# Attention on one core: the lone key tile and the partial sums of four chunks handled side by side, the value matrix moved to the adding stage, the loads issued with the last scores

### Which function is being tuned?

```python
q = jnp.einsum('bsd,ed->bse', input, Wq)
k = jnp.einsum('bsd,ed->bse', input, Wk)
v = jnp.einsum('bsd,ed->bse', input, Wv)
scores = jnp.einsum('bqe,bke->bqk', q, k) / D
attn = jax.nn.softmax(scores, axis=2)
return jnp.einsum('bqk,bke->bqe', attn, v)      # added to the stream: t = t + ...
```

### What was edited?

The attention phase gets six groups (UNITS) of four key tiles per chunk. The probabilities of the 25th tile go to a buffer of their own (`lone`), and are weighed for the whole image in `add_up`, in two passes over the chunks (four, then three), each chunk on 32 columns of the array, into the bank in which the partial sums of the same chunks are added. The combining matrix is now the identity; the result has 32 rows, and the value matrix is applied in the adding stage. The ring's items are dealt out by `due(slot)`: the two passes of image b - 1 in slots 1 and 5, then 175 maxima and the turn over slots 9 to 168 of 175. The loads of image b + 2 are issued in parts as soon as the scores have last read the buffer. Image 0 waits for its own loads alone. In the adding stage the inverse sums are split into three 2-byte parts and spread by one 2-byte product; ScalarE moves the spread values out of PSUM. (`link` waits for each operation of VectorE before the next.)

```diff
-ATTN_COLS = dict(wq=P, wk=P, combine=C + 1, combine_last=C + 1, ident=P, ones=P)
+ATTN_COLS = dict(wq=P, wk=P, combine=C, wv=P, wv_last=P, ident=P, ones=P)
...
-    UNITS = -(-KT // SIDE)
+    UNITS = (KT - 1) // SIDE
+    LONE = KT - 1
-    ITEMS = MAXES + 1 + NCH
+    PASSES = ((0, 4), (4, 3))
+    FIRST_MAX = len(PASSES)
+    ITEMS = FIRST_MAX + MAXES + 1
-    LATE = 12
+    LATE, LAST = 9, 168
+    EARLY = (NCH - 1) * CH
-        probs = ph.sb("probs", [P, 2, 4, 2, CH])
+        probs = ph.sb("probs", [P, 4, 2, CH])
+        lone = [ph.sb(f"lone{u}", [P, NCH, CH]) for u in range(2)]
-        result = ph.sb("result", [C + 1, T])
+        result = ph.sb("result", [P, len(PASSES), CH])
...
+        def due(slot):
+            if slot < 1:
+                return 0
+            if slot < 5:
+                return 1
+            return FIRST_MAX + max(0, min(MAXES + 1, (slot - LATE + 1) * (MAXES + 1) // (LAST - LATE)))
...
             def store(b):
-                sp.dma_start(out_d[bass.ds(b, 1)].rearrange("o c t -> (o c) t"), result[:, :]).then_inc(stored, 16)
+                for a, (first, n) in enumerate(PASSES):
+                    for i in range(n):
+                        c = first + i
+                        sp.dma_start(out_d[b, :, c * CH:(c + 1) * CH], result[C * i:C * i + C, a, :]).then_inc(stored, 16)
-            def body(b, u, more):
-                if more:
-                    rows(b + 1, 1 - u)
-                if not (isinstance(b, int) and b + 2 >= B):
-                    sp.wait_ge(sums_moved, b * NCH + NCH)
-                    load(b + 2, u)
-                if more and not first_image(b):
-                    sp.wait_ge(ring_used, b * ITEMS + 2 * ITEMS + RING)
-                    store(b - 1)
+            def body(b, more):
+                if b > 0:
+                    if more:
+                        sp.wait_ge(combined, b * len(PASSES))
+                        load_values(b + 1)
+                    sp.wait_ge(ring_used, ring_index(b, FIRST_MAX) + RING)
+                    store(b - 1)
+                if b + 2 < B:
+                    sp.wait_ge(scores_ready, b * STEPS + (NCH - 1) * PAIRS)
+                    load_queries(b + 2, slice(0, EARLY))
+                if more:
+                    rows(b + 1)
+                if b + 2 < B:
+                    sp.wait_ge(scores_ready, (b + 1) * STEPS)
+                    load_keys(b + 2)
+                    load_queries(b + 2, slice(EARLY, T))
...
-                pe.matmul(ring_bank(j)[0:C + 1, 0:CH], combine[:, :], sums[u][:, c * CH:(c + 1) * CH], start=True, stop=True).then_inc(combined, 1)
+                for k in range(n):
+                    c = first + k
+                    pe.matmul(ring_bank(i)[C * k:C * k + C, 0:CH], cst[:, at["combine"]], sums[b % 2][:, c * CH:(c + 1) * CH], start=True, stop=False)
+                for k in range(n):
+                    mm = pe.matmul(ring_bank(i)[C * k:C * k + C, 0:CH], values[b % 2][:, LONE, :], lone[b % 2][:, first + k, :], start=False, stop=True)
+                mm.then_inc(combined, 1)
...
-                    for j in range(SIDE):
-                        if SIDE * v + j >= LATE:
-                            item(b, u, SIDE * v + j - LATE, more)
+                    for j in range(max(SIDE, len(ahead))):
+                        for n in range(due(slot - 1), due(slot)):
+                            item(b, n, more)
                         for s, k in ahead[j:j + 1]:
-                            score(b, u, s, k)
-                    weigh(b, u, v)
+                            score(b, s, k)
+                        slot += 1
+                    weigh(b, v)
...
@@ adding stage, TensorE and ScalarE
-            for g in range(G):
-                for half, (first, n) in enumerate(HALVES):
-                    for c in range(first, first + n):
-                        mm = pe.matmul(PS[:, c, 0:CH], pick[:, g, :], row[:, c * CH:(c + 1) * CH], start=True, stop=True)
+            def project(n):
+                for k in range(PAIR):
+                    pe.matmul(PS[:, 4 * (n % 2) + k, 0:CH], wv[:, :], Vf[:, c * CH:(c + 1) * CH], start=True, stop=True)
+            def spread_inverse(n):
+                for k in range(PAIR):
+                    mm = pe.matmul(PS[:, 4 * (n % 2) + PAIR + k, 0:CH], pick16[:, g * P:(g + 1) * P], row[:, c * CH:(c + 1) * CH], start=True, stop=True)
+            for n in range(WORK):
+                act.activation(kept[:, n % 2], PS[:, base:base + PAIR, 0:CH], ACT.Copy).then_inc(moved, 1)
@@ adding stage, VectorE
-                    dve.tensor_tensor(v, v, PS[:, first:first + n, 0:CH], ALU.mult).then_inc(scaled, 1)
+            link(dve.reciprocal(inv[:, :], total[:, :]))
+            for a in range(PARTS_OF):
+                link(dve.tensor_copy(inv_part[:, a, :], inv[:, :]))
+                if a + 1 < PARTS_OF:
+                    link(dve.tensor_tensor(inv[:, :], inv[:, :], inv_part[:, a, :], ALU.subtract))
+                dve.tensor_tensor(v, PS[:, base:base + PAIR, 0:CH], kept[:, n % 2], ALU.mult).then_inc(scaled, 1)
```

More of the change, by code:

```diff
@@ L878, in phase_attn @@
         stored = ph.sem("stored")
-        LOADED = 16 * 2
+        LOADED = 16 * 3
         block = ph.block()
         def steps(v):
-            c, m = v // UNITS, v % UNITS
-            return [c * PAIRS + p for p in range(2 * m, min(2 * m + 2, PAIRS))]
+            c, m = divmod(v, UNITS)
+            return [c * PAIRS + p for p in (2 * m, 2 * m + 1)] + [c * PAIRS + PAIRS - 1] * (m == UNITS - 1)
         def tiles(s):
@@ L889, in tiles, with ring_index, ring_bank @@
             return range(2 * p, min(2 * p + 2, KT))
[L891 to L900, removed]
+        def ring_index(b, j):
+            return (b + 1) * ITEMS + j
+        def ring_bank(i):
+            return PS[:, RING_BANK + i % RING, :]
+        def due(slot):
[4 more added lines that the diff above has]
+            return FIRST_MAX + max(0, min(MAXES + 1, (slot - LATE + 1) * (MAXES + 1) // (LAST - LATE)))
@@ L910, in rows, with load_queries, load_keys, load_values @@
-            def rows(b, u):
+            def load_queries(b, cols):
+                sp.dma_start(queries[b % 2][0:PARTS, cols], queries_d[b, :, cols]).then_inc(loaded[b % 2], 16)
+            def load_keys(b):
+                sp.dma_start(keys[b % 2][0:PARTS, 0:T], keys_d[b]).then_inc(loaded[b % 2], 16)
+            def load_values(b):
+                sp.dma_start(values[b % 2][:, :, :].rearrange("p k v -> p (k v)"), values_d[b]).then_inc(values_loaded[b % 2], 16)
+            def rows(b):
                 sp.wait_ge(neg_split, b + 1)
@@ L929, in _ @@
+            load_keys(0)
+            load_queries(0, slice(0, EARLY))
+            load_queries(0, slice(EARLY, T))
             sp.dma_start(cst[:, :], const).then_inc(fixed_loaded, 16)
             sp.dma_start(sigma[:, :], sigma_d).then_inc(fixed_loaded, 16)
[L931 to L938, removed]
@@ L939, in _ @@
-            sp.wait_ge(stored, 16 * B)
+            load_values(0)
+            load_keys(1)
+            load_queries(1, slice(0, EARLY))
+            load_queries(1, slice(EARLY, T))
+            load_values(1)
+            rows(0)
+            for b in range(B):
+                body(b, b < B - 1)
+            sp.wait_ge(ring_used, ring_index(B - 1, 2 * len(PASSES)) + RING)
+            store(B - 1)
+            sp.wait_ge(stored, 16 * NCH * B)
         @block.tensor
         def _(pe):
-            def ring_free(b, j):
-                pe.wait_ge(ring_used, b * ITEMS + j + 1)
@@ L977, in score, with turn @@
-            def score(b, u, s, k):
+                    pe.wait_ge(loaded[b % 2], (b // 2 + 1) * LOADED)
+                pe.wait_ge(ring_used, i + 1)
+                pe.matmul(ring_bank(i)[:, 0:CH], queries[b % 2][0:PARTS, n // NCH * P:(n // NCH + 1) * P],
+                          keys[b % 2][0:PARTS, n % NCH * CH:(n % NCH + 1) * CH], start=True, stop=True).then_inc(max_ready, 1)
+            def turn(b, i):
+                pe.wait_ge(ring_used, i + 1)
+                pe.wait_ge(neg_ready, b + 1)
+                pe.transpose(ring_bank(i)[0:KT, 0:P], neg[:, :], cst[:, at["ident"]]).then_inc(neg_turned, 1)
@@ new lines, in add_up @@
+            def add_up(b, a, i):
+                first, n = PASSES[a]
+                pe.wait_ge(ring_used, i + 1)
+                pe.wait_ge(sums_moved, b * NCH + first + n)
+                pe.wait_ge(probs_ready, b * STEPS + (first + n) * PAIRS)
+                for k in range(n):
[4 more added lines that the diff above has]
+                mm.then_inc(combined, 1)
@@ L978, in score, with item @@
+            def item(b, j, more):
+                i = ring_index(b, j)
+                if j < FIRST_MAX:
+                    if b > 0:
+                        add_up(b - 1, j, i)
+                elif more and j < FIRST_MAX + MAXES:
+                    largest(b + 1, j - FIRST_MAX, i)
+                elif more:
+                    turn(b + 1, i)
```

(168 more changed lines are left out.)

132 lines of the change are left out of this document (46 added, 86 removed).

### What does the profiler show before the change?

The page is one execution under the profiler, slowest core; times in us unless marked ns, Lnnn a source line. Parts: engine busy times, 40 slices in busy tenths (PEclk is TensorE's granted clock), DMA queues, the critical chain, the costliest instruction groups (busy, mean ns, idle before and its releaser), DMA issues. The chain is left out here.

```text
span 5801.2 us, 106293 instructions
## 1 busy us (share of the span) xinstructions
PE 4889.6 (84%) x43569; PEld 2162.7 (37%) x43569; DVE 4334.7 (75%) x7002; ACT 2949.2 (51%) x4614; POOL 343.3 (6%) x162
## 2 busy tenths in 40 slices
PE   3767757773999999999999996877999999999677
PEld 2454444631233332333333221323444444444323
DVE  7887785454888887888888771685888888888477
ACT  1233325351176666666666664315666666666220
POOL 0222220000000000000000002000000000000100
PEclk7878888997699999999999998888999999999879
DMA  1000000017000000000000102442111111110545
GB/s 52 2 2 2 2 2 24 23 46 190 15 12 15 15 15 24 20 15 15 15 15 15 29 7 60 117 107 81 41 35 29 41 35 29 41 35 18 127 114 134
DMA packets 92458, 234.56 MB, mean 40 GB/s; under 512 B 36736, under 2 KB 69504, under 8 KB 84608
## 3 DMA queue, kind: packets, MB, share of 16 engines
q1 hardware_dynamic: 91088, 221.38, 15.3%
q10 hardware_dynamic: 912, 6.69, 0.5%
HBM read 147.39 MB, written 80.41 MB: 39 GB/s over the span
## 5 line engine op out<-in xcount | busy, mean ns | idle before, releaser
L1050 DVE TENSOR_REDUCE attn_block_max<-PS 128x1 f32<-128x448 f32 x2800 | 1549.3, 617 | 325.6 <-PE PS L952 321.3
L1036 ACT ACTIVATE attn_probs<-PS,attn_sigma 128x896 f32<-128x896 f32 (+1 forms) x1456 | 1347.3, 975 | 635.9 <-PE PS L983 635.8
L952 PE MATMUL PS<-attn_keys,attn_queries 96*128 96x448 f16 x2800 | 1011.0, 368 | 76.4 <-DMA attn_queries<-queries_d 63.1
L983 PE MATMUL PS<-attn_queries,attn_keys 98*128 98x448 f16 x2800 | 952.6, 355 | 27.9 <-ACT attn_probs L1036 24.1
L997 PE MATMUL PS<-attn_probs,attn_values 128*32 128x448 f32 x5600 | 750.3, 552 | 2.3 <-ACT attn_probs L1036 2.3
L952 PEld LDWEIGHTS PS<-attn_keys,attn_queries 96*128 96x128 f16 x2800 | 272.9, 97 | 909.4 <-DVE attn_block_max L1050 710.9
L2426 DVE TENSOR_TENSOR mamba_mix<-mamba_ex,mamba_gs 128x896 f32<-128x896 f32 x448 | 486.2, 1085 | 18.0 <-DVE mamba_xs L2405 10.6
L2209 ACT ACTIVATE mamba_ex<-PS 128x448 f32<-128x448 f32 x896 | 438.0, 541 | 113.2 <-PE PS L2060 112.0
L983 PEld LDWEIGHTS PS<-attn_queries,attn_keys 98*128 98x128 f16 x2800 | 260.0, 98 | 260.7 <-ACT attn_probs L1036 128.5
L2072 PE MATMUL PS<-mamba_mix,mamba_xe 128*32 128x112 f32 x7168 | 269.5, 264 | 50.2 <-DVE mamba_mix L2426 45.4
L640 DVE TENSOR_TENSOR ffn_xe<-ffn_rep,PS 128x896 f32<-128x896 f32 x224 | 240.0, 1084 | 61.9 <-PE PS L427 57.7
(11 more groups left out here) (301 smaller groups left out, 7168.9 us busy)
## 6 DMA issues: line engine op xcount, KB each, us to landing
ffn_rep<-tokens_d SPq DMA_DIRECT2D x224, 224.0 KB, 4.5
mamba_taps<-tokens_d SPq DMA_DIRECT2D x64, 392.0 KB, 6.9
tokens_d<-N SPq DMA_DIRECT2D x12, 1568.0 KB, 5.1
out_d<-mamba_out SPq DMA_DIRECT2D x32, 392.0 KB
mamba_add_val<-out_d SPq DMA_DIRECT2D x16, 784.0 KB, 34.4
attn_keys<-keys_d SPq DMA_DIRECT2D x16, 588.0 KB, 5.3
attn_queries<-queries_d SPq DMA_DIRECT2D x16, 588.0 KB, 7.2
sums_d<-attn_result SPq DMA_DIRECT2D x16, 404.2 KB
```

The costliest lines, as they stand in the source:

```text
L952: pe.matmul(ring_bank(n)[:, 0:CH], queries[u][0:PARTS, n // NCH * P:(n // NCH + 1) * P], keys[u][0:PARTS, n % NCH * CH:(n % NCH + 1) * CH] ...
L983: mm = pe.matmul(PS[:, 2 * ((s + u) % 2) + k % 2, 0:CH], keys[u][:, k * P:(k + 1) * P], queries[u][:, s // PAIRS * CH:(s // PAIRS + 1) * C ...
L1036: act.activation(probs[:, (c + u) % 2, p % 4, 0:n, :], PS[:, bank:bank + n, 0:CH], ACT.Exp, scale=sigma[:, 0:1]).then_inc(probs_ready, 1)
L1050: dve.tensor_reduce(block_max[:, n // NCH, n % NCH:n % NCH + 1], ring_bank(n)[:, 0:CH], AX.X, ALU.max).then_inc(ring_used, 1)
```

### What were the times without the change?

| what | value |
|---|---|
| time, median of 3 runs | 5801.15 us (5791.68 to 5807.18) |
| time of the profiled execution | 5802.97 us |
| its span | 5801.2 us, mean granted clock 0.922 |
| TensorE busy in the span | 4889.6 us (84%) |
| VectorE busy | 4334.7 us (75%) |
| ScalarE busy | 2949.2 us (51%) |
| 2,800 reductions to maxima (L1050) | 1549.3 us busy, 617 ns each |
| 5,600 passes of `weigh` (L997) | 750.3 us busy, 552 ns each |
| first maximum to last move of the sums | 1458.6 to 3554.6 us |

### What was predicted before the run?

TensorE was taken to set the attention phase's pace, VectorE only a little behind. Fifteen images save 120 us, start 8, last image and tail 7, adding stage 0: 5801 - 135 = 5666, stated as 5660 us, range 5615 to 5705.

### Did it help?

Run time went down by 1.2%.

The kernel after takes 5733.01 us (median of 4 runs, 5721.14 to 5737.98) against 5802.28 us for the kernel before (4 runs, 5791.68 to 5807.18): a ratio of 0.9878, with a 95% interval of 0.9865 to 0.989. It is faster, by 69 us, where 141 were forecast, and lies above the range of 5615 to 5705 us. The profiled spans are 5734.7 and 5801.2 us, 66.5 us apart.

A forecast was written before the change was run, and what follows sets the result against it.

The forecast's parts named there:

- about 8 us of TensorE's work: Attention phase, per image: lone tiles and combining products fall from near 11.5 us to near 3.6 us of TensorE time.
- the forecast's 117: Attention phase: one image takes about 117 instead of 125 us, so fifteen images give 120 us.
- a group of four key tiles with its maxima: Attention phase: near 4.5 maxima per group instead of 4; 2.52 us becomes about 2.65 where VectorE limits.
- the stretch of the maxima at 103 us: Attention phase, per image: 39 groups of about 2.65 us take 103 us.
- the forecast's 0.56: VectorE's maxima: three pipelined reductions take 1.69 us, 0.56 us each.
- such a wait, 0.31 us: VectorE in the attention phase: idle 0.31 us before three pipelined reductions.
- the ring might hide the reductions altogether: Attention phase: the ring of three banks hides the reductions, a little more gain, so 5660 instead of 5666 us.
- the way to a slower kernel: Denser work lowers the granted clock to 0.90: sixteen images grow 13 us each, ending near 5870 us; slower, chance 0.03.
- The adding stage: Four-byte spreading products traded for value products of the same size, with more engine hops: 0, give or take 10 us.
- Start and tail: Start waits for one image's loads instead of two, 8 us; the last image and the tail give 7 us.

### Why was the prediction half right?

**The direction, and the work removed, were right.** The forecast took about 8 us of TensorE's work out of each image, by weighing the lone tiles and adding the partial sums in two groups instead of seven times each. With VectorE's reductions cut to half their columns, an image of the new kernel over which the granted clock stays at 1.00 takes 116.6 us, about the forecast's 117, against 126.1 on average before: the work is gone. (The forecast took 125 us for an image before, 1.1 too few; without that slip it would have forecast 17 us more gain, and missed by more.)

**The step that failed: a group of four key tiles with its maxima, forecast at 2.65 us, and with it the stretch of the maxima at 103 us.** Between the first and the last of an image's 175 maxima the work of six lone tiles, 5.2 us of TensorE, is gone, and the stretch went from 107.72 to 107.27 us only. The forecast saw that the maxima now come near 4.5 to a group instead of 4, and made an average of it: 39 groups at about 2.65 us. The groups are not alike. Those with four maxima stayed at 2.52 us, TensorE's own time; those with five took 2.99, where TensorE's own time is 2.71. VectorE's reductions alone do not explain that either: a waiting one starts 0.53 us after the one ahead of it (the forecast's 0.56 shared the longer record of the last one among three), so that five need 2.67 us. What makes 2.99 is the wait after the weighing. TensorE weighs for 0.89 us, and its next product can be reduced 0.40 us after its start, while the ring of three banks held about 1.05 us of reductions when the weighing began; VectorE stood idle for the missing 0.24 us. The forecast quoted such a wait, 0.31 us, and its 2.65 leaves room for less than half of it; that the ring might hide the reductions altogether it named as a further gain.

**The main cause of the shortfall is this: in groups with more than four maxima VectorE, with its wait after the weighing, sets the pace.** With the reductions cut to half their columns and TensorE's work left as it is, the stretch fell from 107.27 to 102.82 us: VectorE costs 4.45 us per image, 67 us over fifteen. With one score product issued ahead of the maximum in the last slot of each group, and no work changed, it fell to 105.5 us, 27 us over fifteen images, and the kernel from 5733 to 5692 us. The same exchange in the kernel before won 0.14 us per stretch, and leaving the lone tiles' weighing out of the kernel before shortened its stretch by 2.7 of the 5.2 us removed.

The Trainium skill says on its page "VectorE: DVE Perf Modes", section "The perf-mode tier table (the rule you actually need)", that a reduction has only the slowest mode, from PSUM as from SBUF. The traces show nothing faster: the record of a reduction of 448 columns is 617 ns long in the kernels before and after, and that of one of 224 columns 389 ns, 1.0 ns for each column between them.

**The clock: forecast as the way to a slower kernel, and it did take a part, in another way.** The forecast priced a lower granted clock, from denser work, over whole images. In the stretches of the maxima the clock stayed at 1.00. What came was a short stretch per image after a pause. After the turn of the maxima, where TensorE had stood idle for 1.33 us waiting for the last reductions and 0.72 us for an exponential, the granted clock was 0.50 for about 3 us in all fifteen images, and the weighings that fall there took 3.15 us instead of 1.78. With the order of score and maximum exchanged, the same instructions at the turn met this in three of fifteen images only, and turn to first maximum took 12.47 us in most images against 13.94: 1.47 us per image, 22 us in all. With the halved reductions it came in four of fifteen. In the kernel before, TensorE pauses for 1.28 us at the turn as well, but seven combining products follow it, and the clock was 1.00 throughout. In that kernel and the two made from it by one edit, no half-clock stretch stood behind any of the 42 turns with these products; in each of the three one turn, the first that closes an image, has none behind it, and in two of the three the clock fell there, some 6 us after the turn. That the idle time makes the clock fall fits all these rows, but no run kept TensorE busy at the turn in the new kernel, and why this kernel meets it in every image and the one with score and maximum exchanged in every fifth was not settled. The Trainium skill, page "TensorE: Matmul & The Clock Gate", section "HAM oscillation — how this bites in real kernels", describes a loop whose every round falls back to the slow clock in a wait, and pays each time. That it recurs in every round agrees with the trace here; the pauses in it are of 3 to 5 us, and the longest one here was 1.33 us.

**The adding stage: forecast at no change, give or take 10 us; it is 8.8 us longer.** That lies within the margin, but the hops between engines, which the forecast gave as the reason to doubt, are the small part. The timeline of the kernel after, at the head of the stage (L1192 are the value products, L1197 the spread inverse sums, L1181 ScalarE's move of them):

```profile
3494.84 19.81 ACTq L1175 DMA_DIRECT2D attn_add_val<-sums_d  x16
...
3509.59 0.93 PE L1197 MATMUL PS<-attn_add_row,attn_add_pick 48*128 48x448 bf16 x4
3514.69 1.73 ACT L1181 ACTIVATE attn_add_kept<-PS 128x896 f32<-128x896 f32 x2 [34.90 <-issue]
...
3516.86 3.35 PE L1192 MATMUL PS<-attn_add_val,attn_add_wv 128*128 128x448 f32 x4 [6.35 <-DVE attn_add_val L1227]
...
3521.00 3.35 PE L1192 MATMUL PS<-attn_add_val,attn_add_wv 128*128 128x448 f32 x4
```

ScalarE issues the sixteen loads of the sums until 3514.65 and begins its first move only then, 4.2 us after the first spread values are there (3510.52). Before, it issued the same loads but had no move to make. The first multiplication starts 27.6 us after the stage's first instruction, against 25.4 before: 2.2 us. TensorE meanwhile stands idle for 6.35 us, and the granted clock then is down again:

```profile
3509.00:3529.00 20.00, 13.65 (x24) 4.20 (x22) 6.46 (x6) 3.56 (x4) 3.70 (x2) 0.66 0.98 210
```

In the half-clock part of these 20 us a pair of chunks takes 4.14 us (3516.86 to 3521.00). At full clock it takes 2.19:

```profile
3537.91 1.77 PE L1192 MATMUL PS<-attn_add_val,attn_add_wv 128*128 128x448 f32 x4
...
3539.62 0.55 PE L1197 MATMUL PS<-attn_add_row,attn_add_pick 48*128 48x448 bf16 x2
3540.10 1.09 DVE L1230 TENSOR_TENSOR X<-X,attn_add_val 128x896 f32<-128x896 f32 x1
3540.12 1.77 PE L1192 MATMUL PS<-attn_add_val,attn_add_wv 128*128 128x448 f32 x4
3540.20 0.92 ACT L1181 ACTIVATE attn_add_kept<-PS 128x896 f32<-128x896 f32 x1 [1.26 <-PE PS L1197]
3541.15 1.09 DVE L1227 TENSOR_TENSOR attn_add_val<-PS,attn_add_kept 128x896 f32<-128x896 f32 x1
```

Here two sets of banks pass TensorE, ScalarE and VectorE in turn: the products of one pair start at 3537.91, its spread values at 3539.62, its move at 3540.20, its multiplication at 3541.15, and the next products into the same banks at 3542.30, 4.39 us for two pairs. Three of the fourteen pairs ran at half clock and took 12.35 us together, 5.8 us more than at full; with the 2.2 us ahead of them that is 8.0 of the 8.8, and leaves under 1 us for the hops. In two other kernels whose adding stage is the same code, it took 62.6 us with two such pairs (the kernel with halved reductions) and 66.3 us with four (the one with score and maximum exchanged), against 64.7 with three. No run undid ScalarE's wait or the pause.

**Start and tail: 15 us forecast, 26 measured.** Waiting for one image's loads instead of two, and with the padding alone cleared ahead of it, the phase turned its first maxima 13.4 us earlier (8 forecast); in the three kernels that load as before, the first maximum started between 1454.4 and 1464.7 us, so that this number is good to some 5 us. The last image with what follows it was 12.7 us shorter (7 forecast).

The balance, from the two profiles: forecast 120 + 15 - 0 = 135 us, measured 50.8 + 26.1 - 8.8 - 1.6 = 66.5 us. Over fifteen images the forecast is 69 us too high: the new image took 122.7 us and not 117 (4.3 us more in the stretch of the maxima, the rest outside it, where the half-clock stretch costs about 1.4), which is 86 us, less the 17 us of the slip in the old image.

### What carries over to other kernels?

When two engines share a loop, taking work from the first buys time only down to what the second needs, waits included; price each kind of round by both engines, with the idle time that the second has in it, and not by an average over rounds. A short ring must be full just before the producer turns to something long: which of two independent instructions comes last ahead of the long one was worth 0.16 us a round here. And where a change takes work away at a boundary, the engine that set the pace may pause there: look at the granted clock of that stretch, not of the phase. Where an engine issues loads ahead of its first computation, look at when the last of them is out: here it was 4.2 us too late.

### What did the runs show of the hardware?

- TensorE's granted clock fell to half for about 3 us although its longest pause just before was 1.33 us: from 2273.00 to 2276.20 it was busy for 1.15 us in all. The kernel with score and maximum exchanged issues the same instructions with the same pauses at its turn, and its clock stayed at 1.00 there in twelve of fifteen images.
- The half-clock stretches came 122.88 us apart, as the images did, and as long as every image had one the images agreed within 0.1 us; in the kernel with score and maximum exchanged images took 119.64 us without such a stretch and about 121.1 with one.
- Four four-byte products on 32 columns each took 0.89 us side by side where one alone took 0.87 us: four for the price of one.
- A product of TensorE was open to VectorE 0.40 us after its start (2255.60 to 2256.00), and waiting reductions of 448 columns followed each other at 0.53 us, though the record of each is 0.617 us long.
- In the adding stage a pair of chunks took 4.14 us at a granted clock of 0.50 and 2.19 us at 1.00, and the lower clock came back after TensorE had stood idle for 6.35 us.
